# Feed-forward products as three single passes of upper and lower halves, with the halves made by VectorE and GpSimd

## What was changed

The inputs and weights of the nine products with w1 and w2 are kept as two fp32r parts, an upper one (a rounding copy) and a lower one (full minus upper), and each product is three matmuls of one pass: upper x upper, upper x lower, lower x upper. The halves of the normalised tile are made by VectorE, the upper half of `hm` by VectorE and its lower half by GpSimd. The weights are split once a layer, w1 padded from 341 to 352 columns. The loop over tiles is unrolled.

```diff
         def steps(eng, step):
-            with eng.Fori(0, NT // 2 - 2) as p:
-                step(2 * p, 0, 3)
-                step(2 * p + 1, 1, 3)
-            for t in range(NT - 4, NT):
-                step(t, t % 2, NT - 1 - t)
+            for t in range(NT):
+                step(t, t % 2, min(3, NT - 1 - t))
...
                     for a in range(2):
-                        last = nc.tensor.matmul(p_u[0:HW[r], 2 * n + a, :],
-                                                W["w1"][:, a * HID + r * P:a * HID + r * P + HW[r]], fh[:, j, :],
-                                                start=True, stop=True)
+                        c0 = a * HIDP + r * P
+                        last = product(nc, p_u[0:HW[r], 2 * n + a, :], [w[:, c0:c0 + HW[r]] for w in W["w1"]],
+                                       (fh_hi[:, j, :], fh_lo[:, j, :]), True, True)
                     last.then_inc(up_mm, 1)
 
                 def down(t, r):
-                    pe.wait_ge(hm_done, 3 * t + r + 3)
+                    pe.wait_ge(hlo_done, 3 * t + r + 1)
                     if r == 0:
                         pe.wait_ge(y_done, t + 1)
-                    nc.tensor.matmul(p_d[:, :], W["w2"][0:HW[r], r, :], hm[0:HW[r], r, :], start=r == 0,
-                                     stop=r == 2).then_inc(down_mm, 1)
+                    product(nc, p_d[:, :], [w[0:HW[r], r, :] for w in W["w2"]],
+                            (hm_hi[0:HW[r], r, :], hm_lo[0:HW[r], r, :]), r == 0, r == 2).then_inc(down_mm, 1)
 
                 def step(t, j, ahead):
-                    pe.wait_ge(fh_done, t + 2)
+                    pe.wait_ge(flo_done, t + 1)
...
                     dve.wait_ge(xn_done, t + 3)
+                    if t >= 1:
+                        dve.wait_ge(flo_done, t)
+                    nc.vector.tensor_scalar(fh[:, :], xn[:, :], W["ln"][:, 0:1], W["ln"][:, 1:2],
+                                            ALU.mult, ALU.add).then_inc(fh_done, 1)
+                    dve.wait_ge(fh_done, t + 2)
                     dve.wait_ge(up_mm, 3 * t + 1)
-                    nc.vector.tensor_scalar(fh[:, j, :], xn[:, :], W["ln"][:, 0:1], W["ln"][:, 1:2],
-                                            ALU.mult, ALU.add).then_inc(fh_done, 1)
+                    upper(nc.vector, fh_hi[:, j, :], fh[:, :]).then_inc(fhi_done, 1)
+                    dve.wait_ge(fhi_done, t + 1)
+                    lower(nc.vector, fh_lo[:, j, :], fh[:, :], fh_hi[:, j, :]).then_inc(flo_done, 1)
 
                 def step(t, j, ahead):
                     for r in range(3):
...
                         dve.wait_ge(down_mm, 3 * t + r + 1)
+                        if t >= 1:
+                            dve.wait_ge(hlo_done, 3 * (t - 1) + r + 1)
                         nc.vector.scalar_tensor_tensor(out=hm[0:HW[r], r, :], in0=p_u[0:HW[r], 2 * n, :],
                                                        scalar=W["b1"][0:HW[r], r:r + 1], in1=gg[0:HW[r], n, :],
                                                        op0=ALU.add, op1=ALU.mult).then_inc(hm_done, 1)
+                        dve.wait_ge(hm_done, 3 * t + r + 3)
+                        upper(nc.vector, hm_hi[0:HW[r], r, :], hm[0:HW[r], r, :]).then_inc(hhi_done, 1)
...
+            @block.gpsimd
+            def _(pool):
+                for t in range(NT):
+                    for r in range(3):
+                        pool.wait_ge(hhi_done, 3 * t + r + 1)
+                        pool.wait_ge(down_mm, 3 * t + r + 1)
+                        lower(nc.gpsimd, hm_lo[0:HW[r], r, :], hm[0:HW[r], r, :], hm_hi[0:HW[r], r, :]).then_inc(hlo_done, 1)
...
+            def ff_parts(n):
+                scope = PhaseMemory(nc, f"fw{n}_")
+                w1 = [scope.sb(f"w1_{z}", [P, 2 * HIDP]) for z in ("hi", "lo")]
+                w2 = [scope.sb(f"w2_{z}", [P, 3, P]) for z in ("hi", "lo")]
+                split_parts(nc, f"fp{n}_", [[a[:, :] for a in (w1_w, *w1)],
+                                            [a[:, :, :].rearrange("q a b -> q (a b)") for a in (w2_w, *w2)]], ff_loaded[n], 32)
+                return scope, W[n] | {"w1": w1, "w2": w2}
```

More of the change, by code:

```diff
@@ L1433 @@
 HR = HID - 2 * P
+HIDP = 352
 LN_SCALE = 65536.0
@@ L1992, in feed_forward @@
         xn = m.sb("xn", [P, TILE])
-        fh = m.sb("fh", [P, 2, TILE])
+        fh = m.sb("fh", [P, TILE])
+        fh_hi = m.sb("fh_hi", [P, 2, TILE])
+        fh_lo = m.sb("fh_lo", [P, 2, TILE])
         gg = m.sb("gg", [P, 2, TILE])
         hm = m.sb("hm", [P, 3, TILE])
+        hm_hi = m.sb("hm_hi", [P, 3, TILE])
+        hm_lo = m.sb("hm_lo", [P, 3, TILE])
         p_c = m.ps("p_c", [P, 2, 512])
@@ L2009, in feed_forward @@
         hm_done = m.sem("hm_done")
+        fhi_done = m.sem("fhi_done")
+        flo_done = m.sem("flo_done")
+        hhi_done = m.sem("hhi_done")
+        hlo_done = m.sem("hlo_done")
         down_mm = m.sem("down_mm")
@@ L2341, in build @@
             wo_w = dd.sb("wo_w", [P, 4, P])
-            w1_w = dd.sb("w1_w", [P, 2 * HID])
+            w1_w = dd.sb("w1_w", [P, 2 * HIDP])
             w2_w = dd.sb("w2_w", [P, 3, P])
             dv = [dd.sb(f"dv{n}", [P, 13]) for n in range(2)]
-            W = [{"qk": qk_w, "v": [w[:, :] for w in v_w], "wo": wo_w, "w1": w1_w, "w2": w2_w,
+            W = [{"qk": qk_w, "v": [w[:, :] for w in v_w], "wo": wo_w,
                   "scales": dv[n][:, 0:4], "b1": dv[n][:, 4:10], "ln": dv[n][:, 10:13]} for n in range(2)]
@@ L2381, in build @@
                 shifted_copy(nc, f"sf{n}_", y, sh)
[L2382 to L2389, removed]
+                ff_scope, ff_w = ff_parts(n)
+                with ff_scope:
+                    if n == 0:
+                        scope, to_split = attention_weights(1)
+                        with scope:
+                            feed_forward(nc, "ff0_", ff_w, y, sh, center, mean, eps_col[:, :])
+                            split_parts(nc, "wp1_", to_split, attention_loaded[1], 64)
+                    else:
+                        feed_forward(nc, "ff1_", ff_w, y, sh, center, mean, eps_col[:, :])
             add_gated(nc, "ag_", x, y, mod1[:, 5, :], out)
@@ L2480, in layout @@
             f"f_wo{n}": c(i["L1_ffn_wo"][n].reshape(4, P, P).transpose(1, 0, 2)),
-            f"f_w1{n}": c(i["L1_ffn_w1"][n]),
+            f"f_w1{n}": c(np.pad(i["L1_ffn_w1"][n].reshape(P, 2, HID), ((0, 0), (0, 0), (0, HIDP - HID))).reshape(P, 2 * HIDP)),
             f"f_w2{n}": c(w2.reshape(3, P, P).transpose(1, 0, 2)),
```

## The program it belongs to

```python
h = shift_token(x)
mu = h.mean(-1, keepdims=True)
var = h.var(-1, keepdims=True)
h = (h - mu) / jnp.sqrt(var + 1e-05) * lg + lb
h = h @ w1 + b1                      # 128 -> 2 * 341
a, g = jnp.split(h, 2, axis=-1)
h = a * jax.nn.gelu(g, approximate=False)
x = x + h @ w2 + b2                  # 341 -> 128
```

## The kernel as it stood

| what | value |
|---|---|
| median of three runs | 2397.68 us (2396.94 to 2401.29) |
| profiled execution, its time / its span | 2396.69 us / 2395.0 us |
| feed forward of layer 0 / layer 1, where its instructions lie | from 1812 to 1903 us / to 2384 us |
| PE busy, 1836 to 1886 us | 46.31 of 50 us, granted clock 1.00 |
| DVE / ACT / POOL busy, same stretch | 20.16 / 31.17 / 0.00 us |
| gelu (L2093), ACT, 128x512 | 686 ns |
| table load, ACT | 1283 ns, two a step |
| y (L2130), DVE | 750 ns |
| xn (L2115), DVE | 682 ns |
| stores of `hm` 0 in two successive steps | start 2340.30 and 2349.93 us |

### Its profile

One profiled execution on the slowest core, in us unless ns is written; L12 is line 12 of the kernel. 1 busy time (PEld: TensorE's weight loads), 2 busy tenths in 40 slices (PEclk: granted clock), 3 DMA queues, 4 the chain that ended last, 5 costly groups with the idle time before them and its releaser, 6 DMA issues. The chain is left out here.

```text
span 2395.0 us, 41835 instructions
## 1 busy us (share of the span) xinstructions
PE 2031.7 (85%) x13932; PEld 1233.0 (51%) x13932; DVE 1613.0 (67%) x4205; ACT 1310.7 (55%) x2701; POOL 894.6 (37%) x808
## 2 busy tenths in 40 slices
PE   6968878875999999749999958989887789899877
PEld 3312323224777777337777726556553256556532
DVE  3549888865888888558888646566562465755634
ACT  4235445343666665315444437686684466857854
POOL 0029999943000000534444505444450044544500
PEclk9879999996999999869999979999998899999999
DMA  1022233312112110452220011101100011011000
GB/s 65 2 72 101 75 106 105 105 71 73 36 36 58 49 36 1 154 174 54 54 54 26 11 75 34 34 2 34 34 2 27 10 34 34 2 34 34 2 0 36
DMA packets 43183, 116.64 MB, mean 49 GB/s; under 512 B 4584, under 2 KB 13568, under 8 KB 40512
## 3 DMA queue, kind: packets, MB, share of 16 engines
q1 hardware_dynamic: 42976, 114.03, 15.7%
HBM read 82.69 MB, written 16.12 MB: 41 GB/s over the span
## 5 line engine op out<-in xcount | busy, mean ns | idle before, releaser
L607 PE MATMUL ms_p_y<-ms_st,k_consts 128*128 128x512 f32 x512 | 257.0, 628 | 77.5 <-DVE ms_st L572 77.2
L572 DVE TENSOR_TENSOR_SCAN ms_st<-ms_ring,ms_inp 128x1024 f32<-128x1024 f32 x128 | 289.4, 2283 | 47.0 <-POOL ms_inp L539 35.4
L539 POOL TENSOR_TENSOR ms_inp<-ms_w,ms_Bb 128x1024 f32<-128x1024 f32 x128 | 296.3, 2359 | 6.8 <-DVE ms_st L572 6.8
L1774 ACT ACTIVATE at_sqq<-at_sqk,at_nb,at_rnq 128x128 f32<-128x128 f32 x512 | 246.7, 496 | 4.9 <-DVE at_nb L1891 4.9
L835 ACT ACTIVATE mo_hid<-mo_p_up,b_gw 128x512 f32<-128x512 f32 x256 | 169.6, 692 | 131.4 <-PE mo_p_up L82 130.7
L1850 DVE SCALAR_TENSOR_TENSOR at_oT<-at_bank,d_dv,d_tables 128x512 f32<-128x512 f32 x256 | 180.4, 746 | 85.5 <-ACT at_sqq L1734 43.3
L506 ACT ACTIVATE ms_ring<-a_delta 128x1024 f32<-128x1024 f32 x128 | 131.5, 1028 | 181.8 <-DVE ms_st L572 172.7
L1969 POOL TENSOR_TENSOR at_sqq<-at_sqq,at_rs 128x256 f32<-128x256 f32 x256 | 164.1, 650 | 165.6 <-DVE at_rs L1899 164.2
L1319 ACT ACTIVATE ba_pT<-ba_p_t 128x512 f32<-128x512 f32 x240 | 133.1, 596 | 161.7 <-PE ba_p_t L1203 159.8
L607 PEld LDWEIGHTS ms_p_y<-ms_st,k_consts 128*128 128x128 f32 x512 | 90.5, 194 | 243.4 <-DVE ms_st L572 172.8
L1170 POOL TENSOR_SCALAR_AFFINE_SELECT ba_pT<-ba_pT 128x512 f32<-128x512 f32 x224 | 138.7, 637 | 171.0 <-ACT ba_pT L1319 169.7
(11 more groups left out here) (244 smaller groups left out, 4908.3 us busy)
## 6 DMA issues: line engine op xcount, KB each, us to landing
ms_Bb<-B_scratch SPq DMA_DIRECT2D x16, 2048.0 KB
mo_wb<-w_scratch SPq DMA_DIRECT2D x8, 2048.0 KB
at_v_mid<-at_v SPq DMA_DIRECT2D x24, 512.0 KB, 4.4
qk_scratch<-rq_hi SPq DMA_DIRECT2D x32, 256.0 KB, 4.5
c_kst<-qk_scratch SPq DMA_DIRECT2D x16, 416.0 KB
c_qx<-qk_scratch SPq DMA_DIRECT2D x64, 104.0 KB
bw_w_full<-in_W SPq DMA_DIRECT2D x2, 2048.0 KB
qk_scratch<-rq_lo SPq DMA_DIRECT2D x16, 256.0 KB, 4.6
```

Source lines behind the costliest of these rows:

```text
L539: nc.gpsimd.tensor_tensor(inp[:, at % NI, :], w[:, c, :], Bb[:, q % 2, i, :], ALU.mult).then_inc(inp_done, 1)
L572: nc.vector.tensor_tensor_scan(st[:, at % NT, :], ring[place(b, k) % ND][:, :], inp[:, at % NI, :], 0.0, ALU.mult, ALU.add).then_inc(st_do ...
L607: last = nc.tensor.matmul(p_y[:, c, a, :], ident, st[:, at % NT, a * TILE:(a + 1) * TILE], start=False, stop=n == NS - 1)
L1774: nc.scalar.activation(pr[:, H % RP, c, :], ms[:, H % 2, c, :], ACT.Exp, bias=nb[:, H % 2, c:c + 1], scale=rnq[:, i, 4 * hf + c:4 * hf + c ...
```

## Forecast, written ahead of the run

TensorE was taken to bound the feed forward before, and after the change a 12.9 us step chain through GpSimd twice. The sum was 2397.7 + 48 (steps) + 8 (weight splits) - 2 (unrolling) = 2452 us, between 2430 and 2476.

## Measured

Change in run time: +2.7%.

The changed kernel takes 2464.47 us (2463.29 to 2465.62, four runs) against 2397.90 us for the kernel before beside it: 1.027 times as long, 95% interval 1.0255 to 1.0284, or 66.6 us more.

What follows compares the result with a forecast made beforehand.

Steps and rivals of the forecast that it cites:

- TensorE as the bound before, and its saving: Feed forward: TensorE bounds a step at 9.5 us before; nine cheaper products would bring TensorE alone to 8.0 us.
- The loop that closes through down 0 and up 2: Feed-forward step, y to y with two GpSimd links: 12.3 us, or 12.9 us with hand-overs.
- The sum: Both feed-forward stages: a step about 3 us longer instead of 1.5 us shorter, 16 x 3.0 = 48 us.
- a quick GpSimd: Lower half of hm in each step: if GpSimd takes only 1.2 us, the step is 11.9 us.
- GpSimd's time: Lower half of hm: estimated 1.7 us for 512 elements, from 2.11 us for 640.
- Hand-overs: Between the links of a step's chain: some 0.6 us, taking 12.3 to 12.9 us.
- Splitting the weights: Once a layer, in VectorE and GpSimd with a barrier: adds some 4 us a stage, 8 us in all.
- Unrolling: Loop over tiles in the feed forward: worth a microsecond or two, counted as 2 us less.

## Afterwards

### Why the prediction was right, and which of its terms were off

The prediction was 2452 us (2430 to 2476), a loss of 54 us, from a chain that waits twice a step for GpSimd. The loss is 66.6 us, and the main cause is that chain. With GpSimd's subtraction of hm left out the kernel took 2401.68 us, the time of the kernel before (2402.2 us beside it), where the full change costs 2.7%. With nothing left out, and only up 2 moved ahead of down 0 in TensorE's order, it took 2413.54 us: five sixths of the loss are gone (by ratio 10 instead of 67 us).

- **TensorE as the bound before, and its saving.** Right for the size of a product: in halves it is three passes of 0.23 us against 0.86 us. But before, TensorE was the bound only in the unrolled steps. In the four looped steps of a stage it stood still 1.2 to 1.3 us ahead of down 0, and they took 10.9 to 11.0 us, not the 9.5 us that the prediction gave to all. The two stores of hm 0 that stood 9.6 us apart were those of the last looped step and the first unrolled one; inside the loop they are 11.0 us apart.
- **The loop that closes through down 0 and up 2** (y of one tile to y of the next, with GpSimd twice on the way). Right, and it is the core. In the changed kernel y, the normalised tile with its halves, hm 0, its upper half, GpSimd, down 0, up 2, gelu, hm 2, its upper half, GpSimd and down 2 follow each other without a gap, 13.69 us a step. The sum then took 3.0 us a step, between the 3.4 us of its chain (12.9 less 9.5) and the 2.4 us of a quick GpSimd, and gave no reason for a value between. Shorter TensorE work is worth little there: most of the products are off that chain, and TensorE stands still 2.88 us ahead of down 0.
- **GpSimd's time.** Estimated as 1.7 us from a run of 640 elements, with 1.2 us as the other case; it was 1.27 us, twice a step. The estimate was 0.9 us a step too high. The Trainium skill, GPSIMD Engine Reference, section 3.1, has a two-input operation of 2,048 elements 1.96 times as long there as on VectorE; at 512 elements this trace shows 1.27 against 0.69 us, 1.8 times.
- **The clock, which the prediction left out.** In a step of layer 0, behind a wait of 2.88 us, the granted clock was 0.50, the 1.2 GHz level, and passes were 0.43 us apart instead of 0.23 us; the nine passes of down 0 and up 2 took 3.55 us instead of 2.10 us. With 36 more products, whose results nothing waits for, put into those waits the clock stayed at 1.00 in the steps that had them and the kernel was by ratio 18 us faster, although it did more work; by the traces its two stages were 13.9 us shorter. So this is the largest term that was left out: 1.3 to 1.5 us in each of the first five steps of layer 0 from y to y, and 1.2 us falling to nothing in those of layer 1, where in one step the clock stayed at 1.00 behind a wait of 2.87 us. Why that one was spared is not shown. The Trainium skill, "TensorE: Matmul & The Clock Gate", Part 1, describes the clock as throttled by default and released by activity; by that rule an idle TensorE pays twice, and these traces agree except for that step.
- **Hand-overs.** 0.6 us a step was allowed. In that same step of 13.69 us, with GpSimd at 1.27 us, the listed durations add up to 11.46 us; 13.69 less 11.46 less 1.45 for the clock leaves 0.8 us.
- **Splitting the weights.** 4 us a stage was allowed; TensorE's first product of the stage came 12.44 us after the last y of attention instead of 9.42 us in layer 0, and 10.17 instead of 7.03 us in layer 1, so 3.0 to 3.1 us.
- **Unrolling, as "a microsecond or two".** Some five times too small. Alone it made the kernel 7.8 us faster (4 to 10 us by the ratio of 0.9959 to 0.9982), and the two stages 10.3 us shorter in the trace. In the loop ScalarE's table load of 1.28 us began only when up 0 was done, and TensorE then waited 1.28 us for hm 0; unrolled the load runs during up 0 and that wait is gone. The change took this gain in, so its halves cost more than the 66.6 us that show: an estimated 74 us against an unrolled kernel of plain products (66.6 + 7.8).

The errors partly cancel, and that the forecast came within 13 us is in part luck: GpSimd was over-estimated, the clock left out, and both the steps before and the gain of unrolling under-estimated by the same 1.4 us in half of the steps. Over the fourteen distances from y to y the step grew by 3.7 us on the mean (9.86 to 13.57 us) instead of 3.0 us, 52 us against 42. The starts of the two stages, up to their first y, grew by 9.7 us, where the prediction had 14 (two more steps and the splits).

The up half alone is no gain either. With plain down products again, and all else as changed, the kernel took 2398.23 us, 4 us less than the kernel before. Unrolling alone gave 7.8 us; the two intervals overlap (0.9972 to 0.9992 and 0.9959 to 0.9982), but by the traces the two stages are 6.7 us longer with the halves (192.0 against 185.3 us). The two splits of the weights take most of it, and the steps with all eleven products are no shorter for the cheaper passes, 9.82 us against 9.56 us, because VectorE's halves of the normalised tile (1.07 us) stand ahead of hm 0, and TensorE waits 1.07 us for it.

What stays open: 5.1 of the 66.6 us lie in the profile ahead of layer 0's feed forward, in stages whose code is unchanged. They pile up over several of these: the same instructions start 1.2 us later in the trace of the changed kernel at 582 us, 3.5 us at 1066 us and 4.6 us at 1359 us. With only the loop unrolled, and no halves, the last y of attention came at 1808.67 us, later still, against 1802.71 us before and 1807.82 us after the change; but beside that run the kernel before took 2402.0 us, not 2397.9 us. So the halves are not needed for it, and what moves it was not tried.

### What to carry to other kernels

Before making products cheaper by preparing their operands on other engines, write down the chain of one step from a row's product to the product that needs it, with every preparation in it; when the engine's own order puts the waiting product ahead of work that feeds the next link, the wait is paid as many times as the order crosses it. Then look for work that may stand in that gap: here putting up 2 ahead of down 0 gave back 55 of 67 us. And time the loop and its unrolled tail apart, each between two of its own steps: two step lengths in one stage (10.9 and 9.5 us, with the same eleven products) say that something in the loop form waits.

### What the runs showed of the hardware

- In layer 0, behind TensorE's waits of 2.88 us, the granted clock was 0.50 (1.2 GHz) at once, for some 3 us. In layer 1, behind waits as long, the passes slowed 0.8 to 1.3 us after TensorE had gone on, and behind one wait of 2.87 us not at all (clock 1.00 over the step of 12.35 us). In the run without GpSimd's subtraction, where the wait at the same place was 1.53 us, the clock was 1.00 (2.4 GHz) from the first y of each stage to the last.
- VectorE's copy of hm's upper half takes 0.43 us alone and 0.93 us when it starts 0.62 us into GpSimd's subtraction: it started at 1874.69 us and ended at 1875.62 us, 0.28 us after GpSimd's end (1875.34 us). The Trainium skill, "SBUF — State Buffer", section "SBUF: two separate sides", calls the port pair of VectorE and GpSimd an exclusive lock for a whole instruction; the trace agrees for the copy. VectorE's store of hm itself, which ran beside the same subtraction from 1873.91 us, took its usual 0.74 us. In the changed kernel the slow copy lay off the chain; with up 2 moved ahead it set the pace of GpSimd, 1.66 us from start to start.
- A table load of ScalarE stands behind the wait in a looped step (it begins 1.31 us after the instruction before it has ended) and ahead of it in an unrolled one (0.02 us). Unrolled, the step went from 10.99 to 9.56 us. That the load's place is the cause is read from the two traces; it was not moved alone.
